# Four layers of attention and feed-forward: loops written out, and ScalarE takes over keys and a row norm in the second attention

## The edit

All hardware loops are written out, so the group number of each step is a constant. Stage 2 gets a further segment "third" for its group 2. In it the quantising of a group that comes after the last is left out, and its norm is the plain one that the next stage needs, so that segment "last" no longer norms that group and its steps move up. The copies of the context's codes go: TensorE turns them where they lie. The keys' product moves to the bank of the queries, and ScalarE evacuates both with their scales. For quantised groups ScalarE applies the norm, as scale times x plus shift, and VectorE makes the shift. The mixed inputs of the next stage get memory of their own.

```diff
 def attention(phase, part, following):
     ...
-        ahead = {2: [("ln", 2)], 4: [("qx", 0), ("qx", 1)], 5: [("qx", 2), ("cc", 2)], 6: [("qx", 3)],
+        ahead = {2: [("ln", 2)], 4: [("qx", 0), ("qx", 1)], 5: [("qx", 2)], 6: [("qx", 3)],
                  7: [("xqt", 2), ("cqt", 2), ("scales", 2)]}
         ...
+        if part == "third":
+            ahead = {2: [("ln", 2)]}
     ...
-            ahead = {0: [("ln", 0), ("ln", 1)], 1: [("ln", 2)], 2: turn, 3: [("diff",), ("ln", 0, 1), ("ln", 1, 1)],
-                     5: [("mix",), ("ln", 2, 1)]}
+            ahead = {0: turn, 1: [("diff",), ("ln", 0, 1), ("ln", 1, 1)], 3: [("mix",), ("ln", 2, 1)]}
     ...
-    order = [("cc", 1), ("xqt", 1), ("cqt", 1), ("scales", 1)] if phase == 2 and part == "begin" else []
+    order = [("xqt", 1), ("cqt", 1), ("scales", 1)] if phase == 2 and part == "begin" else []
 
 def plan(phases):
     ...
-        for part, first, count in parts + [("loop", loop, NG - 1 - loop), ("last", NG - 1, 1)]:
+        third = [("third", NG - 2, 1)] if p == 2 else []
+        for part, first, count in parts + [("loop", loop, NG - 1 - loop - len(third))] + third + [("last", NG - 1, 1)]:
     ...
-def steps(engine, segs):
+def steps(segs):
     for seg in segs:
-        if seg.part == "loop":
-            with engine.Fori(seg.first, NG - 1) as i:
-                yield seg.step(i)
-        else:
-            yield seg.step(seg.first)
+        for i in range(seg.first, seg.first + seg.count):
+            yield seg.step(i)
 ...
-        xr = work_q[:, 0:KT * GT].rearrange("p (k n) -> p k n", k=KT)
-        xk = work_q[:, 1024:1024 + KT * GT].rearrange("p (k n) -> p k n", k=KT)
+        xr = w_attn[:, 2048:3072].rearrange("p (k n) -> p k n", k=KT)
+        xk = w_attn[:, 3072:4096].rearrange("p (k n) -> p k n", k=KT)
 ...
 # TensorE
-                        src = xq if stage == "xqt" else cq
+                        src = xq if stage == "xqt" else cq_all[:, st.ahead(at[0])]
                         ...
-                            pe.wait_ge(cq_copied, st.i + at[0] + 1)
+                            pe.wait_ge(cq_read, st.i + at[0] + 1)
                     ...
-                        product(bank[:, 0:D], [(xqT[:, kt, b * P:(b + 1) * P], wq1[:, kt, :]) for kt in range(KT)]
+                        product(bank[:, 0:D], [(xqT[:, kt, b * P:(b + 1) * P], wq1[:, kt, :]) for kt in range(KT)])
+                        product(bank[:, D:2 * D], [(cqT[:, kt, b * P:(b + 1) * P], wkv1[:, kt, 0:D]) for kt in range(KT)]
                                 ).then_inc(a_full, st.a_inc(*key))
                     ...
-                        product(bank[:, 0:D + P], [(cqT[:, kt, b * P:(b + 1) * P], wkv1[:, kt, :])
-                                                   for kt in range(KT)]).then_inc(d_full, st.d_inc(*key))
+                        product(bank[:, 0:P], [(cqT[:, kt, b * P:(b + 1) * P], wkv1[:, kt, D:D + P])
+                                               for kt in range(KT)]).then_inc(d_full, st.d_inc(*key))
                     ...
-                        pe.wait_ge(d_done, st.d_drained("kv", b, n))
                         pe.wait_ge(a_done, st.a_drained("q", b, n))
 # ScalarE
-                    elif stage == "cc":
-                        act.activation(cq[:, :, :], cq_all[:, st.ahead(at[0])], ACT.Copy).then_inc(cq_copied, 1)
                     ...
-                        ins = act.activation(qd[:, b, :], bank[:, 0:D], ACT.Copy, scale=sq[:, b:b + 1])
+                        act.activation(qd[:, b, :], bank[:, 0:D], ACT.Copy, scale=sqk[:, 0, b:b + 1])
+                        ins = act.activation(kd[:, b, :], bank[:, D:2 * D], ACT.Copy, scale=sqk[:, 1, b:b + 1])
                     ...
+                    elif (stage, *at) == ("ln", 2) and ph == 2 and ("qx", 0) in st.seg.order:
+                        act.wait_ge(shift_ready, st.i + 2)
+                        for b in range(GB):
+                            ins = act.activation(xn[:, b, :], x[:, st.normed, b, :], ACT.Identity,
+                                                 scale=rstd[:, b:b + 1], bias=shift[:, b:b + 1])
+                        ins.then_inc(xn_made, 1)
 # VectorE
-                            for b in range(GB):
+                            if ph == 2 and quantised(st):
+                                stt(shift, mv[:, :, 0], -1.0, rstd, ALU.mult, ALU.mult).then_inc(shift_ready, 1)
+                            for b in range(0 if ph == 2 and quantised(st) else GB):
                                 ins = ts(xn[:, b, :], x[:, group, b, :], mv[:, b, 0:1], rstd[:, b:b + 1],
                                          ALU.subtract, ALU.mult)
                     ...
+                            if ph == 2:
+                                dve.wait_ge(xn_made, st.i + 2)
                             largest(am, xn[:, :, :])
                     ...
-                        dve.tensor_copy(sq[:, b:b + 1], sq_mid[:, b:b + 1])
-                        ts(kd[:, b, :], bank[:, 0:D], sk[:, b:b + 1], None, ALU.mult)
-                        ts(vh[:, b, 0:KV1, 0:HD], bank[:, D:D + P].rearrange("p (h f) -> p h f", f=HD), sv[:, b:b + 1], None,
+                        dve.tensor_copy(sqk[:, :, b:b + 1], sqk_mid[:, :, b:b + 1])
+                        ts(vh[:, b, 0:KV1, 0:HD], bank[:, 0:P].rearrange("p (h f) -> p h f", f=HD), sv[:, b:b + 1], None,
                            ALU.mult).then_inc(d_done, st.d_inc(*key))
                     ...
                         dve.wait_ge(diff_ready, st.next + 1)
-                        if ph == 2:
-                            dve.wait_ge(t_full, pair(st, PAIRS - 1, 0) + 1)
```

More of the change, by code:

```diff
@@ L272, with __init__ @@
 class Segment:
-    def __init__(self, phase, part, order, first_step, a_base, d_base, root_base):
-        self.phase, self.part, self.order, self.first = phase, part, order, first_step
+    def __init__(self, phase, part, order, first_step, count, a_base, d_base, root_base):
+        self.phase, self.part, self.order, self.first, self.count = phase, part, order, first_step, count
         self.a_base, self.d_base, self.root_base = a_base, d_base, root_base
@@ L306, in __init__ @@
         if seg.phase in ATTENTION or seg.phase in (3, 5, 7):
-            self.normed = {"begin": 1, "first": 2, "second": 3, "loop": (i + 2) % NG, "last": 0}[seg.part]
+            self.normed = {"begin": 1, "first": 2, "second": 3, "third": 0, "loop": (i + 2) % NG, "last": 0}[seg.part]
         self.following = seg.phase + (1 if seg.part in ("start", "last") else 0)
@@ L356, in normalised @@
     def normalised(self):
-        return self.phase * NG + self.i + 2 + (1 if self.following > 2 else 0)
+        return self.phase * NG + self.i + 2
 def plan(phases):
     order = [("ln", 0), ("ln", 1), ("ln", 2), ("w0", 0), ("xt", 0, 1), ("xt", 1, 1), ("x0",), ("w0", 1), ("c0",), ("w0", 2)]
-    segs = [Segment(-1, "start", order, NG - 1, 0, 0, 0)]
+    segs = [Segment(-1, "start", order, NG - 1, 1, 0, 0, 0)]
     a, d, roots = segs[0].na, segs[0].nd, 0
@@ L371, in plan @@
         loop = {0: 1, 1: 1, 2: 1, 3: 2}.get(p, 0)
-        for part, first, count in parts + [("loop", loop, NG - 1 - loop), ("last", NG - 1, 1)]:
+        third = [("third", NG - 2, 1)] if p == 2 else []
+        for part, first, count in parts + [("loop", loop, NG - 1 - loop - len(third))] + third + [("last", NG - 1, 1)]:
             following = p + 1 if part == "last" else p
-            seg = Segment(p, part, stages(p, part, following if following < phases else 8), first, a, d, roots)
+            seg = Segment(p, part, stages(p, part, following if following < phases else 8), first, count, a, d, roots)
             a += count * seg.na
@@ L498, in flamingo_kernel @@
         o_featT = head_out[:, :, 4:6, :]
-        xq, cq = (w_attn[:, j * 512:(j + 1) * 512].bitcast(BF16).rearrange("p (b f) -> p b f", b=GB) for j in (0, 1))
+        xq = w_attn[:, 0:512].bitcast(BF16).rearrange("p (b f) -> p b f", b=GB)
         xqT, cqT = (w_attn[:, j * 512:(j + 1) * 512].bitcast(BF16).rearrange("p (k n) -> p k n", k=KT) for j in (2, 3))
@@ L591, in flamingo_kernel @@
         nvc = sb("nvc", [P, GB])
-        sq_mid = sb("sq_mid", [P, GB])
-        sq = sb("sq", [P, GB])
+        sqk_mid = sb("sqk_mid", [P, 2, GB])
+        sqk = sb("sqk", [P, 2, GB])
         sc_all = sb("sc_all", [P, NG, GB])
@@ L601, in flamingo_kernel @@
         qst = sb("qst", [P, GB])
-        sk = sb("sk", [P, GB])
+        shift = csm[:, 0, :]
         sv = sb("sv", [P, GB])
@@ L642, in flamingo_kernel @@
         qs_ready = sem("qs_ready")
+        shift_ready, xn_made = sem("shift_ready"), sem("xn_made")
         tail_mean, tail_read = sem("tail_mean"), sem("tail_read")
@@ L653, in flamingo_kernel @@
         pick_ready = sem("pick_ready")
-        cq_read, cq_copied = sem("cq_read"), sem("cq_copied")
+        cq_read = sem("cq_read")
         bo_added = sem("bo_added")
@@ L677, in both @@
         def both(st):
```

(26 more changed lines are left out.)

## The computation

```python
def bit_linear(x, w):
    xn = _rms_norm(x)
    xq = _act_quant(xn)      # codes of a row: round(x * 127 / max|x|), then scaled back
    wq = _weight_quant(w)    # -1, 0 or 1, times one scale
    return einsum("bni,oi->bno", xq, wq)

q = bit_linear(x, wq)        # 16 heads of 16; x is layernorm(x)
k = bit_linear(y, wk)        # 8 heads, y is the context
v = bit_linear(y, wv)
out = layernorm(softmax(q k^T / 4) v) * ln_gamma + ln_beta
out = bit_linear(out, wo)
# ...
x = x + tanh(g_xattn[1]) * out
x = x + tanh(g_ffn[1]) * token_shift_ffn(layernorm(x))
```

## Baseline

| what | value |
|---|---|
| median of 3 runs | 1527.48 us (1521.78 to 1527.66) |
| profiled execution, its own time | 1532.57 us |
| its span | 1530.8 us |
| TensorE busy, granted clock | 1336.7 us, 0.916 |
| VectorE busy | 928.1 us |
| ScalarE busy | 579.8 us |
| GpSimd busy | 480.0 us |

### Its profile

One profiled execution on the slowest core, in us unless ns is written; L12 is line 12 of the kernel. 1 busy time (PEld: TensorE's weight loads), 2 busy tenths in 40 slices (PEclk: granted clock), 3 DMA queues, 4 the chain that ended last, 5 costly groups with the idle time before them and its releaser, 6 DMA issues.

```text
span 1530.8 us, 30603 instructions
## 1 busy us (share of the span) xinstructions
PE 1336.7 (87%) x11514; PEld 1122.3 (73%) x11538; DVE 928.1 (61%) x2077; ACT 579.8 (38%) x1043; POOL 480.0 (31%) x553
## 2 busy tenths in 40 slices
PE   5899999999698999999887776589998889987997
PEld 4677787878587888888665564368877677766997
DVE  5864828365567675666467767756555355544774
ACT  3261624425343233322364442125552255542232
POOL 0270524316374323333334453211110031110332
PEclk9999999998898999999787877799998999996998
DMA  5100000020310211111500000000000000000000
GB/s 200 56 1 1 15 0 14 1 86 4 111 56 30 83 42 69 55 61 51 173 2 2 1 1 1 1 0 18 25 15 1 0 15 15 14 1 1 14 14 28
DMA packets 20413, 48.88 MB, mean 32 GB/s; under 512 B 4761, under 2 KB 11681, under 8 KB 19041
## 3 DMA queue, kind: packets, MB, share of 16 engines
q1 hardware_dynamic: 20320, 47.64, 8.9%
HBM read 45.40 MB, written 2.23 MB: 31 GB/s over the span
## 4 chain that ended last, share of the span: by engine, by line
PE 38%; issue 33%; DVE 13%; POOLq 5%; POOL 5%; ACT 3%; DVEq 2%; DMA 0%; ACTq 0%
PE d_bank L974 7%; PE s_pair L974 6%; PE a_bank L974 5%; PE t_pair L974 3%; PE t_pair L1253 2%; PE s_pair L1253 2%; PE s_pair L1093 2%; POOLq L932 2%; PE d_bank L1093 2%; POOLq L832 1%; DVE xn L1708 1%; PE s_pair L1129 1%; POOL rstds L825 1%; PE t_pair L1137 1%; DVE work_q L1884 1%
## 5 line engine op out<-in xcount | busy, mean ns | idle before, releaser
L1783 DVE TENSOR_REDUCE cmxs<-s_pair 128x8 f32<-128x1024 f32 x96 | 117.2, 1220 | 65.9 <-PE s_pair L1129 64.7
L1137 PE MATMUL t_pair<-work_q,work_k 32*128 32x128 f32 x1536 | 152.8, 317 | 0.0
L1129 PE MATMUL s_pair<-work_k,work_q 32*128 32x256 f32 x768 | 117.3, 426 | 35.6 <-DVE cmxs L1783 18.8
L1137 PEld LDWEIGHTS t_pair<-work_q,work_k 32*128 32x128 f32 x1536 | 128.1, 205 | 2.2
L846 POOL TENSOR_TENSOR work_k_r<-work_k,work_k_r 128x512 fp32r<-128x512 f32 x56 | 74.1, 1322 | 156.7 <-ACT work_k_r L1520 156.7
L1129 PEld LDWEIGHTS s_pair<-work_k,work_q 32*128 32x128 f32 x768 | 76.0, 202 | 51.4 <-issue 36.5
L825 POOL TENSOR_TENSOR rstds<-nv,minus_half 128x4 f32<-128x4 f32 x31 | 33.6, 1085 | 253.2 <-DVE nv L1694 253.1
L875 POOL TENSOR_TENSOR prob<-prob,rden 128x512 f32<-128x512 f32 x64 | 66.7, 1041 | 100.8 <-DVE rden L1800 100.2
L1520 ACT ACTIVATE work_k_r<-work_k 128x512 fp32r<-128x512 f32 x56 | 35.4, 632 | 148.0 <-DVE work_k L1893 128.5
L1134 PE MATMUL t_pair<-c_hi 12*128 12x128 bf16 x768 | 89.2, 229 | 1.8 <-ACT c_hi L1444 1.6
L910 POOL TENSOR_TENSOR c_hi<-cmxs,ones 128x16 bf16<-128x16 f32 x48 | 10.9, 227 | 201.6 <-DVE cmxs L1783 201.4
(11 more groups left out here) (545 smaller groups left out, 4279.6 us busy)
## 6 DMA issues: line engine op xcount, KB each, us to landing
x_hi<-coef_rows SPq DMA_DIRECT2D x16, 512.0 KB, 3.6
c_hi<-coef_rows SPq DMA_DIRECT2D x16, 512.0 KB, 3.8
ctxT<-in_ctxT SPq DMA_DIRECT2D x12, 512.0 KB, 3.5
w_ffn<-in_w SPq DMA_DIRECT2D x3, 1024.0 KB, 7.0
w_ffn<-in_w SPq DMA_DIRECT2D x1, 2304.0 KB, 8.4
work_v<-in_ctx SPq DMA_DIRECT2D x4, 512.0 KB, 3.9
w_ffn<-in_we SPq DMA_DIRECT2D x1, 2048.0 KB
out<-x SPq DMA_DIRECT2D x4, 512.0 KB, 3.0
```

Source lines behind the costliest of these rows:

```text
L1129: mm_s = pe.matmul(s_pair[:, e, f * 256:(f + 1) * 256].rearrange("p (e k) -> p e k", e=2), qT[strip(r), f, seq], kTm[strip(r), f, :, seq], ...
L1137: mm_t = pe.matmul(t_pair[:, e, m * P:(m + 1) * P], kTm[strip(r), f, m % 2, seq_t], qT[strip(r), f, seq_t], start=False, stop=True)
L1783: dve.tensor_reduce(cmxs[:, j // 2 % 2, 2 * (j % 2):2 * (j % 2) + 2, :], s_pair[:, :, :].rearrange("p e (m k) -> p e m k", m=4), AX.X, ALU.max
```

## Measured

Change in run time: -0.45%.

| what | before | after |
|---|---|---|
| median (8 runs each) | 1527.36 us (1521.78 to 1532.56) | 1519.74 us (1518.36 to 1521.68) |
| profiled execution, its own time | 1532.57 us | 1521.27 us |
| its span | 1530.8 us | 1519.6 us |
| TensorE busy, granted clock | 1336.7 us, 0.916 | 1331.2 us, 0.923 |
| VectorE busy | 928.1 us | 907.8 us |

The ratio is 0.9955, with a 95% interval of 0.9934 to 0.9976: 0.45% faster, 7.6 us between the medians, about half of the 15 us that were forecast. VectorE gave up 20.3 us of busy time, the size that was forecast; the path did not follow.

A forecast was written before the change was run, and what follows sets the result against it. VectorE's order of work was taken to set most of the second attention's pace, with TensorE waiting for its row maxima. The terms, 12 + 3 + 3 - 3 = 15 us, gave 1512 us, between 1495 and 1528.

The forecast's parts named there:

- What leaves VectorE is 20 us: Second attention: key evacuation 7.6 us, norm of three groups 6.7 us, and group 0's second norm, moments and one row maximum leave VectorE.
- 12 of the 20 us lie on the path: Second attention: 12 of VectorE's 20 us shorten the time, since part of its work fills waits for TensorE.
- The dropped work of the fifth group: Second attention, VectorE: a second norm of group 0 goes, applications 2.2 us, moments 2.3 us, one row maximum 1.2 us.
- Three us from the copies and from the earlier mixing: Second attention: 3 us gained as copies no longer precede the turned codes and the mixing after the attention starts earlier.
- Three us from the written-out loops: Whole program: perhaps 3 us gained by waits against constants and no back edges.
- ScalarE's added work returns three us: Second attention: ScalarE, 8 us more work on balance for keys and norm, gives back about 3 us of the gain.
- The way to the other side: ScalarE's new work delays exponentials, VectorE's relief falls into waits, loops bring nothing: net 8 us added, 1536 us; slower, chance 0.11.

## Looking back

### Why half of the forecast came

The main cause of the measured 7.6 us (1527.36 to 1519.74 us, ratio 0.9955) is the fifth group. There are four groups, but the kernel before also normed, quantised and turned one after the last; this work is gone, and the last segment's steps moved up. With that work and the old order put back alone, the changed kernel took 1523.85 us, 4.1 us of the 7.6. In the profiles the last stretch of the second attention, from the end of the third group to the first square of the next stage, fell from 49.7 to 42.9 us: 4.1 us by this work, and 2.7 us by the granted clock in eight matmuls at its end, which is luck of the profile. The three stretches before it stayed at 153.4 and 153.7 us. The remaining 3.5 us are not pinned to a part of the change; it is within what the interval (0.9934 to 0.9976) and the spread of the runs allow.

Point by point:

- *What leaves VectorE is 20 us.* Near in size, and the total by luck: its busy time fell from 928.1 to 907.8 us, but in the second attention by 16.6 us. The sum left out the shifts (1.6 us) and the wider copies of scales (3.2 us more); the other 3.7 us of the fall lie ahead of that stage, where the change moved no work.
- *12 of the 20 us lie on the path.* This is the step that failed. For the work that ScalarE took over (7.6 us of keys and 6.7 us of row norm) the value is nil: with both back on VectorE the kernel took 1520.46 us, ratio 0.9950 against 0.9955, at 11.6 us more of VectorE's busy time. In the first three stretches VectorE was busy 11.2 us less and idle 11.5 us more. The argument went from "TensorE's largest wait is for VectorE's row maxima" to "less VectorE work, shorter waits". But the waits follow from the order of the queues. In the second middle group the wait for one row maximum did fall, from 3.7 to 0.8 us, and the wait for GpSimd's split of the maxima grew from 0.8 to 3.1 us, as GpSimd's affine passes stand ahead of the split. The largest wait stands behind a run of 5.6 us on VectorE, the output's quantising, which the change leaves as it was, and that slot took 8.24 us before and 8.20 us after. With the run moved behind the slot's row maximum, the two middle groups went from 44.3 and 44.7 us to 41.9 and 39.4 us; with one of GpSimd's affine operations left out (two passes a group), to 41.2 and 41.5 us. Work that stood elsewhere in VectorE's queue only let VectorE arrive earlier and wait: 1.44 us for GpSimd where it had waited 0.17 us.
- *The dropped work of the fifth group* stood in the same sum, with 5.7 us of VectorE time, and paid 4 to 7 us: up to the fourth reciprocal of the last group, kernels with it took 40.8 to 44.0 us and kernels without it 36.6 or 36.7 us. The mixing for the next stage moved up with it, so an output update on VectorE (1.7 us) no longer stood behind it; TensorE's wait of 3.5 us for that update is gone. A part came back: the wait for the last group's quantised output grew from 4.6 to 7.1 us.
- *Three us from the copies and from the earlier mixing.* The copies gave nothing: of the three waits that were laid to them, 5.0 us, two are there without them at the same length (1.63 and 1.59 us), and the third went with the fifth group. The copy had ended 5.9 us before the evacuation that TensorE waits for. The earlier mixing is part of the last stretch's gain.
- *Three us from the written-out loops.* This term rested on no row of the trace. They gave nothing that can be measured: alone they took 1526.92 us, ratio 0.9996 (0.9978 to 1.0014), with 92 instead of 60 instruction packets on the main instruction queue. The Trainium skill says that a taken branch out of the fetched window stalls the engine, and takes this as a reason to write loops out (Runtime: NRT & Kernel Launch, Instruction fetch mechanics). These runs show no such gain from removing the loops' back edges, and the measurement decides.
- *ScalarE's added work returns three us.* Not shown. With only the row norm back on VectorE the kernel took 1517.41 us (ratio 0.9914), but its second attention was 1 us longer and its interval overlaps; whether the norm on ScalarE costs anything is open. ScalarE's busy time rose by 4.4 us, not by the 8 of the sum; two evacuations of the fifth group's turned codes (2.0 us) went with that group.
- *The way to the other side*, a slower kernel by ScalarE's work before the exponentials, did not come.

The changed kernel's profile is 7 us ahead when the second attention begins, where nothing of the change but the loops acts. That is not a gain of the change either: the kernel with only the loops written out was 12 us ahead there in its profile and has the median of the kernel before.

### What to carry to other kernels

Before a relieved engine's microseconds are counted as gain, look at the longest wait of the engine that waits for it, and see which instructions stand in the queue between the input's arrival and the awaited one. Here taking other work away only moved the waits; moving those instructions, or ending sooner what the group waits for, shortened the groups. With an in-order queue shared by three groups in flight, moving one line behind another (5.0 us) was worth more in the medians than taking 11.6 us of other work off VectorE (nothing). A wait that grows need not be a loss: compare the time from one start to the next, at the clock that was granted. Drop whole pieces of useless work first, above all at the end of a stage, where nothing else fills the gap.

### What the runs showed of the hardware

TensorE's clock fell to its lower level (1.2 GHz) at different places in runs of the same work. Between 365 and 382 us of the kernel before the granted clock was 0.60 although TensorE was busy 16.5 of 17 us, and 25.6 of the 27 us before 367 us at the upper level. From 370 to 380 us it stayed at 0.50 with TensorE busy all 10 us, and a 128x256 matmul took 0.41 us where it takes 0.28 us at the upper level. In the kernel with only its loops written out the clock was 1.00 from 365 to 382 us. This stretch alone moved the profile by about 4 us, as much as half of the gain of the change. Eight 128x512 matmuls at the end of the second attention took 3.70 us at a granted clock of 1.00 and 6.42 us at 0.66.
